# Token-major LayerNorms and output, transposes on TensorE, and key-value sums folded into the output weights

### What does this kernel compute?

```python
def feature_map(x, rf):
    return exp(x @ rf.T / 8 - norm(x))
u = layernorm(x)                                   # x is 2048 x 1024 on a core
q, k, v = split(u @ w_qkv.T)                       # 16 heads
q1, k1 = feature_map(q, rf), feature_map(k, rf)
kv = k1.T @ v                                      # by head, 64 x 64
out = (q1 @ kv) / (q1 @ k1.sum(tokens) + 1e-6)
x = x + out @ w_out.T + b_out
x = x + relu(layernorm(x) @ W1 + b1) @ W2 + b2     # 4096 wide inside
```

### What does the change do?

The host hands over x as it is, and the weights laid out so that one partition's row is contiguous. Both LayerNorms take tiles of 128 tokens with tokens on partitions: VectorE's statistics instructions make mean and variance, one instruction applies them (on VectorE for the first, on ScalarE for the second), and TensorE turns the normalized tile into feature-major with eight transposes. The order within a chunk is keys, values, queries. The key-value products of all chunks add up in three PSUM banks, with a column of ones beside the values that gives the sum of the keys. The finished key-value sum is transposed and multiplied into the output weights (M), the features of the queries are scaled by the reciprocals in place, and one product by tile of 128 tokens gives the attention output token-major. The norms of queries and keys come from products with two columns. The small products stand between the large ones of another step in TensorE's program. The second feed-forward product keeps the hidden tile stationary and moves W2, so its output is token-major; it is added into x2, which is stored from there. GpSimd adds the two output biases to x2. The new core (lines replaced are those shown above):

```diff
...
+def kvbank(p):
+    return bk[5 + p // 3][:, (p % 3) * VS:(p % 3) * VS + 129]
...
+    def transpose1(t):
+        b = bk[2 + t % 2].bitcast(BF16)
...
+        for dc in range(8):
+            mm = pe.transpose(b[:, dc * 128:(dc + 1) * 128],
+                              utok[t % 4][:, dc * 128:(dc + 1) * 128], idn[:])
+        mm.then_inc(pe_t1, 1)
...
+    def keys(c, j):
+        n = 24 * c + j
+        main_free(n)
+        for dc in range(8):
+            o = (j // 2) * 2048 + dc * 256 + (j % 2) * 128
+            mm = pe.matmul(bk[n % 2], wk[:, o:o + 128], uT[c % 2][:, dc * 512:(dc + 1) * 512],
+                           start=dc == 0, stop=dc == 7)
+        mm.then_inc(pe_main, 1)
...
+    def norm_q(c, b):
+        pe.wait_ge(d_sqq, 8 * c + 8)
+        for s in range(4):
+            for p in range(8):
+                mm = pe.matmul(b[:, s * 16 + 2 * p:s * 16 + 2 * p + 2],
+                               sqq[:, p * 512 + s * 128:p * 512 + (s + 1) * 128], obk[:],
+                               start=True, stop=True)
+        mm.then_inc(pe_nq, 1)
...
+    def feat_k(c, s):
+        if s > 0:
+            pe.wait_ge(d_kpre, 4 * c + s)
...
+            pe.wait_ge(a_pq, 8 * c)
+        for p in range(8):
+            mm = pe.matmul(P23[:, p * 128:(p + 1) * 128],
+                           k_c[:, p * 512 + s * 128:p * 512 + (s + 1) * 128], rf2[:],
+                           start=True, stop=True)
+        mm.then_inc(pe_pk, 1)
+    def key_value(c, s):
+        pe.wait_ge(a_kp, 4 * c + s + 1)
+        pe.wait_ge(a_main, v_done(c, s))
+        for p in range(8):
+            mm = pe.matmul(kvbank(p), kp[:, s * 1024 + p * 128:s * 1024 + (p + 1) * 128],
+                           v_v[:, s, p, 0:129], start=c == 0 and s == 0 and p % 3 == 0,
+                           stop=c == NC - 1 and s == 3, skip_group_check=True)
+        mm.then_inc(pe_kv, 1)
+    def denom(t0, t1):
+        for t in range(t0, t1):
+            for p in range(8):
+                mm = pe.matmul(bk[5][:, t * 16 + 2 * p:t * 16 + 2 * p + 2],
+                               qt[:, (t // 4) * 4096 + p * 512 + (t % 4) * 128:
+                                  (t // 4) * 4096 + p * 512 + (t % 4 + 1) * 128],
+                               sc_v[:, p, :], start=True, stop=True)
+        mm.then_inc(pe_den, 1)
...
+    def fold(k):
+        p, r = k // 2, k % 2
...
+                pe.wait_ge(d_m, m_dve(k - 3))
+        pe.matmul(mbank[k % 3], kvT[:, p * 128:(p + 1) * 128],
+                  wout[:, p * 1024 + r * 512:p * 1024 + (r + 1) * 512],
+                  start=True, stop=True).then_inc(pe_m, 1)
+    def recip_rows(n):
+        b = bk[5].bitcast(BF16)
+        pe.wait_ge(d_rb, n + 1)
+        for s in range(8):
+            t = 8 * n + s
+            mm = pe.transpose(b[0:16, s * 128:(s + 1) * 128], Rb[:, t * 16:(t + 1) * 16], idn[:])
+        mm.then_inc(pe_rt, 1)
+    def spread(i, p):
+        n = 8 * i + p
...
+        if n == 0:
+            pe.wait_ge(ld_expf, 16)
+        if p == 0:
+            pe.wait_ge(a_rt, i // 2 + 1)
+        if n >= 2:
+            pe.wait_ge(d_qr, n - 1)
+        pe.matmul(b, expf[:, p * 128:(p + 1) * 128], RT[:, i * 512:(i + 1) * 512],
+                  start=True, stop=True).then_inc(pe_b, 1)
+    def out_proj(t):
+        i, s = t // 4, t % 4
...
+            pe.wait_ge(a_pq, 8 * NC)
+        if t >= 2:
+            pe.wait_ge(d_x2, t - 1)
+        for p in range(8):
+            if s == 0:
+                pe.wait_ge(d_qr, 8 * i + p + 1)
+            for r in range(2):
+                mm = pe.matmul(pt[:, r * 512:(r + 1) * 512],
+                               qt[:, i * 4096 + p * 512 + s * 128:i * 4096 + p * 512 + (s + 1) * 128],
+                               M[:, p * 1024 + r * 512:p * 1024 + (r + 1) * 512],
+                               start=p == 0, stop=p == 7)
+        mm.then_inc(pe_o, 1)
+    def transpose2(t):
+        b = bk[4].bitcast(BF16)
+        pe.wait_ge(a_u2, t + 1)
+        if t >= 1:
+            pe.wait_ge(a_t2, t)
+        for dc in range(8):
+            mm = pe.transpose(b[:, dc * 128:(dc + 1) * 128],
+                              u2k[t % 4][:, dc * 128:(dc + 1) * 128], idn[:])
+        mm.then_inc(pe_t2, 1)
...
+    for t in range(4):
+        transpose1(t)
+    for c in range(NC):
+        last = c == NC - 1
+        for j in range(8):
+            if j == 0:
+                pe.wait_ge(a_t1, 4 * c + 4)
...
+            keys(c, j)
+            if c > 0:
+                feat_q(c - 1, j)
+                if j == 1:
+                    key_value(c - 1, 3)
+                if j == 2:
+                    norm_q(c - 1, bk[2])
+        for i in range(8):
+            values(c, i)
+            if not last:
+                if i % 2 == 0:
+                    if i == 0 and c > 0:
+                        pe.wait_ge(a_nql, c)
+                    if i == 2 and c > 0:
+                        pe.wait_ge(a_pq, 8 * c)
+                    transpose1(4 * (c + 1) + i // 2)
+                if i == 3:
+                    if c == 0:
+                        pe.wait_ge(ld_obk, 16)
+                    norm_k(c)
+            else:
+                if i == 1:
+                    norm_k(c)
+                if 2 <= i < 6:
+                    feat_k(c, i - 2)
+                if i >= 5:
+                    key_value(c, i - 5)
+        for j in range(8):
+            queries(c, j)
+            if not last:
+                if j % 2 == 0:
+                    if j == 0 and c == 0:
+                        pe.wait_ge(ld_rf, 16)
+                    feat_k(c, j // 2)
+                if j >= 3 and j % 2 == 1:
+                    key_value(c, (j - 3) // 2)
+            else:
+                if j == 0:
+                    key_value(c, 3)
+                else:
+                    feat_q(c, j - 1)
+                if j == 2:
+                    pe.wait_ge(a_kvb, 3)
+                    pe.wait_ge(d_kvb, 6)
+                    pe.wait_ge(d_kpre, 4 * c + 4)
+                    b = bk[2].bitcast(BF16)
+                    for p in range(8):
+                        mm = pe.transpose(b[:, p * 128:(p + 1) * 128],
+                                          kvb[:, p * 128:(p + 1) * 128], idn[:])
+                    mm.then_inc(pe_kvt, 1)
+                    pe.wait_ge(a_kvb, 6)
+                    pe.wait_ge(a_pq, 8 * c)
+                    denom(0, 12)
+                if j >= 3:
+                    for k in range(3 * (j - 3), 3 * (j - 2)):
...
+                if j == 5:
+                    recip_rows(0)
+    fold(15)
+    feat_q(NC - 1, 7)
+    for p in range(8):
+        spread(0, p)
+    for t in range(NT):
+        i, s = t // 4, t % 4
+        out_proj(t)
+        if t == 0:
+            pe.wait_ge(d_qr, 7)
+            norm_q(NC - 1, bk[5])
+        if t == 1:
+            pe.wait_ge(a_nql, NC)
+            pe.wait_ge(a_pq, 8 * NC)
+            denom(12, 16)
+        if t == 3:
+            recip_rows(1)
+        if i < NC - 1:
+            spread(i + 1, 2 * s)
+            spread(i + 1, 2 * s + 1)
+        if t >= 2:
+            transpose2(t - 2)
+    for gp in range(NGP):
+        for th in range(2):
...
+                        transpose2(NT - 2 + n)
...
+                        for r in range(2):
+                            mm = pe.matmul(dst[:, r * 512:(r + 1) * 512],
+                                           h_sb[:, icg * 1024 + tt * 128:icg * 1024 + (tt + 1) * 128],
+                                           W2g[gg][:, ic * 1024 + r * 512:ic * 1024 + (r + 1) * 512],
+                                           start=icg == 0, stop=icg == 7)
+                    mm.then_inc(pe_y, 1)
...
+def act_program(act):
...
+    def apply2(t):
+        b = t % 2
+        act.wait_ge(d_ng2, t + 1)
+        act.activation(out=lr2[:, b:b + 1], in_=mv2[:, 2 * b + 1:2 * b + 2], func=AF.Ln,
+                       bias=cst[:, 0:1]).then_inc(a_ln2, 1)
+        act.wait_ge(a_ln2, t + 1)
+        act.activation(out=rs2[:, b:b + 1], in_=lr2[:, b:b + 1], func=AF.Exp,
+                       scale=cst[:, 4:5]).then_inc(a_rs2, 1)
+        act.wait_ge(a_rs2, t + 1)
+        act.activation(out=nm2[:, b:b + 1], in_=ng2[:, b:b + 1], func=AF.Identity,
+                       scale=rs2[:, b:b + 1]).then_inc(a_nm2, 1)
+        act.wait_ge(a_nm2, t + 1)
+        if t >= 4:
+            act.wait_ge(pe_t2, t - 3)
+        act.activation(out=u2k[t % 4][:], in_=x2[t][:], func=AF.Identity,
+                       scale=rs2[:, b:b + 1], bias=nm2[:, b:b + 1]).then_inc(a_u2, 1)
+    def evict_t2(t):
+        act.wait_ge(pe_t2, t + 1)
+        act.copy(out=u2T_v[:, t // 4, :, (t % 4) * 128:(t % 4 + 1) * 128],
+                 in_=bk[4].bitcast(BF16).rearrange("p (dc t) -> p dc t", dc=8)).then_inc(a_t2, 1)
...
+def dve_program(v):
...
+    def stats1(t):
+        v.wait_ge(ld_x[t], 16)
+        o = (t % 4) * 12
+        for h in range(2):
+            v.bn_stats(out=st1[:, o + 6 * h:o + 6 * h + 6],
```

(294 more changed lines are left out.)

1105 lines of the change are left out of this document (327 added, 778 removed).

### Where does the old version spend its time?

How to read it: one execution, slowest core, us unless ns; L and a number is a source line. 1 busy time by engine, 2 the same in 40 slices (tenths; PEclk the granted TensorE clock), 3 DMA queues, 4 the chain that set the end, 5 groups by cost and what they waited for, 6 DMA issues and landing times.

```text
span 886.7 us, 9939 instructions; the slowest of 8 cores (882.9 to 886.7 us)
## 1 busy us (share of the span) xinstructions
PE 804.4 (91%) x3888; PEld 358.2 (40%) x3888; DVE 262.0 (30%) x325; ACT 238.1 (27%) x353; POOL 24.4 (3%) x34
## 2 busy tenths in 40 slices
PE   2787997998989578768999999999999999999997
PEld 0333443444434213223444444444444444444443
DVE  4043233233112556665622113021130211302113
ACT  1226236236244432332330120301203022030220
POOL 3000000000000000000000000000000000000000
PEclk9887997997997759789999999999999999999999
DMA  9992000000000654533200060500605006052103
GB/s 124 155 163 39 1 1 1 1 1 1 1 1 1 133 105 72 119 95 65 78 0 1 1 95 2 94 0 1 95 4 92 1 0 96 4 92 118 73 38 152
DMA packets 34381, 46.89 MB, mean 53 GB/s; under 512 B 1552, under 2 KB 26128, under 8 KB 34336
## 3 DMA queue, kind: packets, MB, share of 16 engines
q0 software_dynamic: 23280, 29.46, 21.9%
q1 hardware_dynamic: 11056, 16.80, 5.8%
HBM read 67.33 MB, written 8.39 MB: 85 GB/s over the span
## 4 chain that ended last, share of the span: by engine, by line
PE 82%; DMA 6%; DVE 4%; issue 3%; ACT 3%; ACTq 0%; DVEq 0%; SPq 0%; POOLq 0%
PE PD L601 12%; PE PA L575 12%; PE PC L601 12%; PE PB L575 12%; DMA xin<-xT 6%; PE PB L370 6%; PE PB L337 5%; PE PC L439 4%; PE PB L439 3%; PE PC L493 3%; PE PD L493 3%; PE PB L541 1%; PE PA L464 1%; ACT qt_sb L649 1%; PE PD L451 1%
## 5 line engine op out<-in xcount | busy, mean ns | idle before, releaser
L575 PE MATMUL PA<-u_sb,qt_sb 128*128 128x512 bf16 x512 | 115.7, 379 | 0.0
L575 PE MATMUL PB<-u_sb,qt_sb 128*128 128x512 bf16 x512 | 115.7, 379 | 0.0
L601 PE MATMUL PC<-woutT_bf,qt_sb 128*128 128x512 bf16 x512 | 115.7, 379 | 0.0
L601 PE MATMUL PD<-woutT_bf,qt_sb 128*128 128x512 bf16 x512 | 115.7, 379 | 0.0
L751 ACT ACTIVATE woutT_bf<-PA,b_sb 128x1024 bf16<-128x1024 f32 x32 | 35.6, 1113 | 266.9 <-PE PA L575 266.9
L934 DVE TENSOR_TENSOR x_sb<-x_sb,PC 128x1024 f32<-128x1024 f32 x24 | 29.3, 1221 | 201.6 <-PE PC L601 201.6
L601 PEld LDWEIGHTS PC<-woutT_bf,qt_sb 128*128 128x128 bf16 x512 | 50.2, 98 | 60.3
L601 PEld LDWEIGHTS PD<-woutT_bf,qt_sb 128*128 128x128 bf16 x512 | 50.2, 98 | 60.3
L575 PEld LDWEIGHTS PA<-u_sb,qt_sb 128*128 128x128 bf16 x512 | 50.0, 98 | 60.5
L575 PEld LDWEIGHTS PB<-u_sb,qt_sb 128*128 128x128 bf16 x512 | 50.0, 98 | 60.5
L337 PE MATMUL PB<-u,wq_bf 128*128 128x512 bf16 x256 | 58.5, 391 | 4.2 <-DVE u L786 4.2
(11 more groups left out here) (130 smaller groups left out, 625.7 us busy)
## 6 DMA issues: line engine op xcount, KB each, us to landing
qt_sb<-w POOLq DMA_DIRECT2D x16, 1024.0 KB, 9.5
xin<-xT SPq DMA_DIRECT2D x8, 1024.0 KB, 9.7
outT<-ostg SPq DMA_DIRECT2D x16, 512.0 KB, 2.7
xin<-xT POOLq DMA_DIRECT2D x3, 1024.0 KB, 36.0
wq_bf<-wqkvT POOLq DMA_DIRECT2D x2, 1024.0 KB, 19.0
wk_bf<-wqkvT POOLq DMA_DIRECT2D x2, 1024.0 KB, 30.6
wv_bf<-wqkvT POOLq DMA_DIRECT2D x1, 2048.0 KB, 39.2
woutT_bf<-woutT POOLq DMA_DIRECT2D x1, 2048.0 KB, 23.6
```

Source lines behind the costliest of these rows:

```text
L575: mm = pe.matmul(dst[:, r * 512:(r + 1) * 512], W1g[gg][:, dc * 512 + ic * 128: dc * 512 + (ic + 1) * 128], u2[:, pr * 4096 + dc * 512: pr ...
L601: mm = pe.matmul(dst[:, r * 512:(r + 1) * 512], W2g[gg][:, ic * 1024 + j * 128: ic * 1024 + (j + 1) * 128], h_sb[:, gg * 4096 + ic * 1024 ...
```

### How long did it take before?

| what | value |
|---|---|
| median of the timed runs | 889.48 us |
| the profiled execution's own time | 888.23 us |
| its span on the slowest core | 886.7 us |
| TensorE busy | 804.4 us (91%), 3888 products |
| VectorE busy | 262.0 us (30%) |
| ScalarE busy | 238.1 us (27%) |
| GpSimd busy | 24.4 us (3%) |
| mean granted clock of the cores | 0.937 to 0.940 |

### What happened to the run time?

The kernel now needs 10.4% less time.

The changed kernel took 795.92 to 829.41 us in four runs, median 808.81 us; before, 888.82 to 910.07 us. The ratio of after to before is 0.896, with a 95% interval of 0.894 to 0.899. The profiled execution took 797.9 us, its cores 788.7 to 796.2 us.

What follows compares the result with a forecast made beforehand. TensorE was taken to bound the kernel. First chunk 64, three more chunks 170, chain 12, output tiles 75 and feed-forward 447 gave 768 us; a few us for the clock made it 772 us, between 748 and 802.

Steps and rivals of the forecast that it cites:

- mechanism: Ahead of the feed-forward block: about 65 us of small work put between large products, so that evictions run beneath them.
- first chunk: Start of the kernel: stays bound by its loads, which saturate the queues for 64 us; kept at 64 us.
- output stage: 16 output tiles, each 4.4 us of TensorE against some 4.5 us of addition, scalings and statistics on VectorE: 75 us.
- two others: The three chunks after the first, put at 170 us, and the chain to the first output tile, put at 12 us.
- feed-forward block: Last part: its 2048 products are kept, near 442 us, plus about 5 us for the last addition and store.
- Small products: Ahead of the feed-forward block: transposes, key features and key-value products 32 us, two-column products 15, 512-column products 17; about 65 us.
- second and third chunk: Two of the three chunks after the first, each put at 41.5 + 13 + 2 us; the three together 170 us.
- The chain from the key-value sum to the first output tile: Between chunks and output tiles: from the key-value sum through the folded weights, put at 12 us.
- The feared end: Each of 96 slots between large products waits about 1.2 us for its eviction, clock near 0.8: 936 us; slower given 0.01.

### Why was the prediction right, and where its terms were off?

**The forecast and the result.** Forecast were 772 us, between 748 and 802; the two runs that the ratio uses took 795.92 and 797.9 us, in the upper part of the range (the median of all four, 808.81 us, lies above it). The mechanism held. That the sum stayed in the range owes something to luck: two terms, first chunk and output stage, were 35 us too low together, and two others 16 us too high.

**What made the kernel faster: the order of the products.** The prediction said that the small products, put between large ones, hide the evictions, and that the part ahead of the feed-forward block shrinks while that block stays. That is what happened: the block takes 448.4 us on core 2 where it took 450.3, and the part ahead of it fell from 436.4 to 340.7 us. With the same products and layouts, but the small ones of three chunks and of the output stage in a row, cores 2, 3, 6 and 7, which can be compared, took 860.4 to 861.6 us, against 788.7 to 791.3 us for the same cores of the changed kernel and 886.7 us on core 2 of the kernel before. On core 2 the row costs 72 of the 98 us gained: 41 us in the four chunks (284.3 against 243.5) and 32 us in the output stage with the chain ahead of it (129.2 against 97.2). Both halves of the mechanism are in the rows. Of the 72 us, 40 are time in which TensorE has no work (95.6 against 55.3 us), and 32 are added busy time for the same products (766.1 against 733.8 us), as the granted clock falls. In the second chunk the time without work is 0.4 us and the granted clock 1.00; in a row they are 9.2 us and 0.92, and the chunk takes 64.4 us and not 50.2. The 72 us are the price of a row in the layout of the changed kernel, which has one buffer for key features where the kernel before has two; TensorE waited 15.3 us for that buffer in the row, and how much a second one would have saved was not tried.

**The rest.** The other 25 us on core 2 (886.7 - 861.6) were not taken apart by a run; 15 of them lie in the output stage (144.1 against 129.2), where the folded weights and the scaling in place replace the numerator products. The removed sums over ones were not the main cause: the kernel before without 112 of its 128 such products was only 9 us faster (0.990 of its time), though 112 x 0.216 = 24 us of work at full clock went. Waits that the products had covered came out (for the squares of the second LayerNorm 5.7 us, where it was 1.2), and the granted clock fell from 0.92 to 0.89 in a chunk.

**Small products.** They were put at 65 us; with 55 ns for each of the 128-column products (0.44 us for eight in a row) and 25 ns for each of the two-column ones (0.81 us for 32), they come to some 56 us. The Trainium skill, page "TensorE: Matmul & The Clock Gate", section "Wait — 56ns, not 53.3ns?", says that the distance of two products does not fall below about 25 ns however few columns they have, and gives 55.6 ns for 128 columns at full clock; this trace agrees with both. The second and third chunk were put at 56.5 us each and took 50.2: beside 41.5 us of large products, 8.7 us were left where 15 had been put for small products and waits. The fourth took 61.0 us, since the folded weights and denominators are made in it.

**The first chunk was mis-sized.** It was put at 64 us and took 82.1 us on core 2. The 64 us were a stretch in which the loads saturate, not the length of the first chunk, which ended at 100.6 us in the kernel before. In the changed kernel TensorE has nothing to do for the first 14.5 us and is busy for 54.9 us of the rest. It starts its keys at 22 us, works through seven of eight, and waits 8.5 us: the fourth tile of the next chunk is loaded only after the first value weights have landed (26.7 us after their issue, on the slowest core), its own load takes 10.1 us, and ScalarE waits for its statistics before it evicts more keys. With ScalarE's reciprocal deviations of that chunk moved behind the last key eviction the kernel took 792.49 to 795.74 us, no clear gain over 795.92 and 797.9 us: the tile's transposes then waited 4.7 us for the same load.

**The output stage was mis-sized.** It was put at 75 us, at VectorE's 4.5 us by tile, and took 92.1 us on core 2. VectorE was not the pace: TensorE waited 14.0 us for transposed tiles whose eviction stood on ScalarE behind the LayerNorm of a tile two later. With the eviction ahead of it that wait was 0.2 us, the stage 83.2 us on core 2 and 78.9 to 81.3 us on the others, and the kernel took 780.31 and 781.71 us. So the 75 us were near what the stage takes without that wait; ScalarE's order was missing from the prediction. The chain from the key-value sum to the first output tile was put at 12 us; 5.1 us of it (243.5 to 248.6) stand by themselves, and most of the rest runs between the queries of the fourth chunk.

**The sum.** On core 2 the terms came to 82.1 + 161.4 + 5.1 + 92.1 + 448.4 = 789.1 us against 64 + 170 + 12 + 75 + 447 = 768 us. The feared end, a wait of 1.2 us in each slot with a clock near 0.8, is what the kernel in a row shows in part: waits of 1.6 to 1.95 us in front of key features, and a clock of 0.76 in its output stage.

### What carries over to other kernels?

Where small products each need an eviction before the next, try them between large products of another step. In a row they paid the eviction each time here, and the clock fell for the large products after them: the keys behind one such row ran their first 8.7 us at a mean granted clock of 0.80. Removing TensorE work that only covers a wait can return little (here 9 us for 24), so look at what ends the wait behind a product before counting its time as gain. When the program orders of three engines are woven, an in-order engine that evicts for TensorE should not first wait on something younger: that order alone cost 14 us of waits here.

### What was not expected of the hardware?

VectorE was slowed while GpSimd worked. The squaring of the queries on VectorE (128x512, bf16) has a mean of 615 ns on the slowest core, against 423 ns before, but this mean hides two kinds: on core 2 the median is 426 ns, and three of the 32 took 1.79 to 2.58 us. These three lie in the 9.8 us in which GpSimd adds a bias to four tiles (core 2, start, us):

```profile
220.46 9.82 POOL L241 TENSOR_TENSOR x<-x,boutB 128x1024 f32<-128x1024 f32 x4 [67.59 <-DMA x<-x]
221.29 6.79 DVE L873 TENSOR_TENSOR sqq<-q_c 128x512 bf16<-128x512 bf16 x3
```

The cast of the last reciprocals (128x64) took 2.43 us on the slowest core, also under GpSimd's additions, where the cast of three times as many took 0.38 us; TensorE waited 2.5 us for it. On the slowest core of the kernel with the later reciprocal deviations the same cast took 5.58 us, and TensorE waited 5.6 us. That GpSimd's additions hold VectorE up is read from these times; no run left the additions out. They took 2.35 to 2.37 us each for 128x1024, twice VectorE's 1.22 us, and 75 us in all, so work moved to GpSimd was not free for TensorE.
